# Two graph layers in split float32: the waits of TensorE moved from the slab to each of its three products

**Profiler page.** How to read it: one execution, slowest core, us unless ns; L and a number is a source line. 1 busy time by engine, 2 the same in 40 slices (tenths; PEclk the granted TensorE clock), 3 DMA queues, 4 the chain that set the end, 5 groups by cost and what they waited for, 6 DMA issues and landing times.

```text
span 2178.5 us, 27282 instructions
## 1 busy us (share of the span) xinstructions
PE 2164.9 (99%) x9820; PEld 1798.1 (83%) x9820; DVE 1662.8 (76%) x1744; ACT 1418.8 (65%) x1552; POOL 18.4 (1%) x40
## 2 busy tenths in 40 slices
PE   8999999999999999999999999999999999999999
PEld 7888888888888888888888888888888888888887
DVE  8998878786776765866878686777786777777799
ACT  8898776675665654655766565666675666656575
POOL 0000000000000000000000000000000000000000
PEclk9999999999999999999999999999999999999999
DMA  9998888686766665766877676767676767778795
GB/s 363 367 360 331 310 309 291 249 305 253 263 253 222 242 231 193 262 239 215 311 275 293 236 293 233 271 266 270 255 294 253 271 249 291 267 271 308 291 362 204
DMA packets 85122, 600.32 MB, mean 276 GB/s; under 512 B 9456, under 2 KB 9712, under 8 KB 14000
## 3 DMA queue, kind: packets, MB, share of 16 engines
q1 hardware_dynamic: 80352, 579.90, 71.8%
q0 software_dynamic: 4688, 19.34, 2.4%
HBM read 590.81 MB, written 8.39 MB: 275 GB/s over the span
## 4 chain that ended last, share of the span: by engine, by line
PE 95%; DVE 2%; ACT 1%; DMA 1%; issue 1%; SPq 0%; DVEq 0%; ACTq 0%
PE lead_acc L873 52%; PE side_acc L873 27%; PE work_ps L873 14%; PE work_ps L815 2%; DVE a_rest L634 1%; DMA a_ring<-in_adj_t 1%; ACT a_high L473 1%; PE side_acc L815 1%; DVE g_rest L638 0%; PE work_ps L808 0%; ACT h_all L430 0%; DVE stats L577 0%; PE lead_acc L889 0%; DVE mean_var L586 0%; DVE x_buf L627 0%
## 5 line engine op out<-in xcount | busy, mean ns | idle before, releaser
L634 DVE TENSOR_TENSOR a_rest<-a_ring,a_high 128x1024 fp32r<-128x1024 f32 x1104 | 1326.0, 1221 | 493.4 <-ACT a_high L473 481.7
L473 ACT ACTIVATE a_high<-a_ring 128x1024 fp32r<-128x1024 f32 x1104 | 1161.4, 1058 | 718.0 <-PE side_acc L873 596.8
L873 PE MATMUL lead_acc<-a_high,g_high 128*128 128x512 f32 x1738 | 540.3, 392 | 3.0 <-DVE g_rest L638 2.5
L873 PE MATMUL lead_acc<-a_rest,g_high 128*128 128x512 f32 x1738 | 535.8, 389 | 0.0
L873 PE MATMUL lead_acc<-a_high,g_rest 128*128 128x512 f32 x1738 | 535.2, 389 | 0.0
L873 PEld LDWEIGHTS lead_acc<-a_rest,g_high 128*128 128x128 f32 x1738 | 326.3, 188 | 68.3
L873 PEld LDWEIGHTS lead_acc<-a_high,g_rest 128*128 128x128 f32 x1738 | 326.3, 188 | 68.0
L873 PEld LDWEIGHTS lead_acc<-a_high,g_high 128*128 128x128 f32 x1738 | 322.4, 188 | 71.6 <-DVE a_rest L634 3.3
L873 PE MATMUL side_acc<-a_high,g_high 128*128 128x512 f32 x896 | 276.4, 390 | 1.4 <-DVE g_rest L638 1.4
L873 PE MATMUL side_acc<-a_high,g_rest 128*128 128x512 f32 x896 | 276.0, 389 | 0.0
L873 PE MATMUL side_acc<-a_rest,g_high 128*128 128x512 f32 x896 | 275.9, 389 | 0.0
(11 more groups left out here) (57 smaller groups left out, 466.0 us busy)
## 6 DMA issues: line engine op xcount, KB each, us to landing
a_ring<-in_adj_t SPq DMA_DIRECT2D x551, 1024.0 KB, 4.9
x_rows<-x_buf POOLq DMA_DIRECT2D x8, 512.0 KB, 5.3
h_all<-in_adj_t POOLq DMA_DIRECT2D x4, 1024.0 KB, 5.9
part<-in_x_rows POOLq DMA_DIRECT2D x7, 512.0 KB, 6.1
out_rows<-o_buf POOLq DMA_DIRECT2D x7, 512.0 KB, 4.0
h_all<-x_rows POOLq DMA_DIRECT2D x6, 512.0 KB, 3.5
a_ring<-in_adj_t SPq DMA_DIRECT2D x2, 512.0 KB, 5.4
part<-in_x_rows SPq DMA_DIRECT2D x2, 256.0 KB, 2.8
```

Source lines behind the costliest of these rows:

```text
L473: nc.scalar.activation(a_high[:, u % DEPTH], slab_of(blk, u), ACT.Copy).then_inc(high_ready, 1)
L634: rest = nc.vector.tensor_tensor(a_rest[:, u % DEPTH], slab_of(blk, u), a_high[:, u % DEPTH].bitcast(F32), ALU.subtract)
L873: mm = nc.tensor.matmul(acc[:, cols(half)], w[:, g, u], a[:, u % DEPTH, cols(half)], start=opens and u == 0 and (w, a) == (g_high, a_high) ...
```

**Timings so far.**

- time, median of 3 runs: 2180.39 us (2179.93 to 2180.75)
- profiled execution: its time, its span: 2180.3 us, 2178.5 us
- TensorE (PE) busy: 2164.9 us, 99%
- weight loads (PEld) busy: 1798.1 us, 83%
- VectorE (DVE) busy: 1662.8 us, 76%
- ScalarE (ACT) busy: 1418.8 us, 65%
- granted clock of TensorE: 1.00 throughout
- HBM traffic: 275 GB/s over the span
- chain that ended last: PE 95%, DVE 2%, ACT 1%, DMA 1%, issue 1%

**Task.**

```python
h = jnp.maximum(_layernorm(x, axis=-1), 0.0)
x = x + (h @ W_self.T + (adj @ h) @ W_neigh.T + b)
h = jnp.maximum(_layernorm(x, axis=-1), 0.0)
g = jax.nn.relu(adj @ (h @ W1) + b1)
g = jax.nn.relu(adj @ (g @ W2) + b2)
x = x + g
```

**Modification.** TensorE no longer waits for everything that a slab brings before its first matmul. Ahead of the first product it waits for `a_high` (and for `g_high` where rows are new), ahead of the second for `a_rest`, ahead of the third, where rows are new, for `g_rest`, which has a semaphore of its own. `rest_ready` is raised right after `a_rest` on every slab; the loads of the ring wait on it too. Where a slab serves two sums, each product is done for both sums before the next product begins. The number of matmuls and weight loads, and their shapes, stay the same.

```diff
@@ VectorE, split_block
                     dve.wait_ge(high_ready, blk.n * SLABS + (u + 1))
-                    rest = nc.vector.tensor_tensor(a_rest[:, u % DEPTH], slab_of(blk, u),
-                                                   a_high[:, u % DEPTH].bitcast(F32), ALU.subtract)
+                    nc.vector.tensor_tensor(a_rest[:, u % DEPTH], slab_of(blk, u),
+                                            a_high[:, u % DEPTH].bitcast(F32), ALU.subtract).then_inc(rest_ready, 1)
                     if u % HALF == 0 and splits_rows(blk):
                         dve.wait_ge(g_high_ready, rows_split(blk) * 2 + (u // HALF + 1))
-                        rest = nc.vector.tensor_tensor(
+                        nc.vector.tensor_tensor(
                             g_rest[:, a:b, u:u + HALF].rearrange("p g s f -> p g (s f)"),
                             h_all[:, a:b, bass.ds(blk.j * R + u * F, HALF * F)],
                             g_high[:, a:b, u:u + HALF].rearrange("p g s f -> p g (s f)").bitcast(F32),
-                            ALU.subtract)
-                    rest.then_inc(rest_ready, 1)
+                            ALU.subtract).then_inc(g_rest_ready, 1)
@@ TensorE
+            PRODUCTS = (g_high, a_high), (g_high, a_rest), (g_rest, a_high)
+
+            def wait_for(blk, u, w, a):
+
+                new_rows = u % HALF == 0 and splits_rows(blk)
+                if (w, a) == (g_high, a_high):
+                    pe.wait_ge(high_ready, blk.n * SLABS + (u + 1))
+                    if new_rows:
+                        pe.wait_ge(g_high_ready, rows_split(blk) * 2 + (u // HALF + 1))
+                elif a is a_rest:
+                    pe.wait_ge(rest_ready, blk.n * SLABS + (u + 1))
+                elif new_rows:
+                    pe.wait_ge(g_rest_ready, rows_split(blk) * 2 + (u // HALF + 1))
@@ TensorE, product_block
-                    pe.wait_ge(rest_ready, blk.n * SLABS + (u + 1))
-                    for g, acc, opens in accs:
-                        for w, a in ((g_high, a_high), (g_high, a_rest), (g_rest, a_high)):
+                    for w, a in PRODUCTS:
+                        wait_for(blk, u, w, a)
+                        for g, acc, opens in accs:
                             for half in range(HALVES):
                                 mm = nc.tensor.matmul(
                                     acc[:, cols(half)], w[:, g, u], a[:, u % DEPTH, cols(half)],
@@ TensorE, last_slabs
                     for u in range(SLABS - BY_HALVES, SLABS):
-                        if half == 0:
-                            pe.wait_ge(rest_ready, blk.n * SLABS + (u + 1))
-                        for w, a in ((g_high, a_high), (g_high, a_rest), (g_rest, a_high)):
+                        for w, a in PRODUCTS:
+                            if half == 0:
+                                wait_for(blk, u, w, a)
```

More of the change, by code:

```diff
@@ L249, in build @@
         g_high_ready = sem("g_high_ready")
+        g_rest_ready = sem("g_rest_ready")
         rest_ready = sem("rest_ready")
```

**After the run.** New time over old: 0.9982, so close to no change.

The changed kernel takes 2176.85 us (median of 22 runs, 2176.18 to 2179.92) against 2180.72 us (22 runs, 2179.92 to 2183.19). The ratio is 0.9982, with a 95% interval of 0.9976 to 0.9988: 3.9 us faster, where the forecast of 2178.9 us gave 1.5 us. The profiled executions differ by 4.1 us in their spans.

What follows compares the result with a forecast made beforehand. TensorE was taken to bound the kernel where the change acts. Savings of 0.88 us at 39 us and about 0.8 us at 1044 us gave 2180.4 - 1.7 = 2178.7 us, taken as 2178.9, between 2177.2 and 2182.0.

Steps and rivals of the forecast that it cites:

- TensorE bounds the kernel, and a fulfilled wait costs nothing: In steady stretches TensorE sets the pace, 0.227 us per matmul; the fulfilled wait at a slab's head has no visible cost.
- the way to slower that the prediction feared most: Added waits in each of 1104 slabs hold up weight preloading even when fulfilled: 12 us, 2192 us; chance of slower 0.13.
- Two waits lie on the path: Of TensorE's waits for g_rest, most fall in the first 39 us, gaining nothing; those at 39.44 and 1044.11 us count.
- The saving at 39 us: At the slab starting at 39.44 us, the first two products run while g_rest is made: 0.77 + 0.11 = 0.88 us saved.
- The saving at 1044 us: At 1044.11 us, 0.60 us idle, some 0.16 us hidden by overlap and a slow first pair: about 0.8 us.
- 0.2 us aside for loads: Loads filling the first 200 us may take a little of the gain: 2178.9 us taken instead of 2178.7.

**Why the forecast held in its mechanism and missed in its size.**

The forecast was 1.5 us faster, from 2180.4 to 2178.9 us; the change brought 3.9 us, 2180.72 to 2176.85. ("Stall" below is the time by which a pair of matmuls starts later than TensorE's steady pace of 0.227 us per matmul would let it; where two numbers are added, the second is the slow first pair behind the wait.)

The cause of the gain: VectorE makes `a_rest`, then on slabs with new rows `g_rest` (0.6 to 1.2 us), then the next slab's `a_rest`, one after the other. Before the change TensorE's first matmul of such a slab waited for the end of `g_rest`. Now its first product needs only ScalarE's copies, and its first two products, 0.91 us, cover `g_rest`, while the first product of each slab, 0.45 us, covers an `a_rest` that comes late behind it. With all waits of a slab put back at its head and all else of the change kept, the kernel took 2180.64 us, as the kernel before did in the same session (ratio 1.0000, interval 0.9991 to 1.0009); with only the order over two sums taken back it took 2176.89 us, ratio 0.9981, where the changed kernel has 0.9982. So the places of the waits are the cause of the gain: without them none of it is left.

**TensorE bounds the kernel, and a fulfilled wait costs nothing: right.** The pace of 0.227 us per matmul is the same before and after. With 6,132 fulfilled waits added to the kernel before it took 2180.72 us against 2180.64 (ratio 1.0001, interval 0.9992 to 1.0010), so the way to slower that the prediction feared most, 12 us for added waits that hold up weight loads, does not exist here. The Trainium skill, "TensorE: Matmul & The Clock Gate", section "Step-by-step: what each phase is for", says that TensorE pulls weight loads ahead of matmuls in flight. The trace agrees so far as it shows: a weight load of 0.19 us is hidden behind the matmuls where the wait was fulfilled, and after a late wait the first pair takes 0.70 to 0.74 instead of 0.62 us. The first pair behind the small products with the layer weights takes 0.71 us as well, in both kernels, so it is no part of the gain.

**"Two waits lie on the path": wrong, and this is the step that failed.** The prediction read the waits of TensorE for `g_rest` (2.5 us before `lead_acc` in six, 1.4 us before `side_acc` in two), put most of them into the first 39 us, where they cost nothing, and counted one at 39.44 and one at 1044.11 us. In fact only two of the eight, 0.8 us, lie in the first 39 us. Three of the six `lead_acc` waits lie later, at 213 (0.57 us), 1068 and 1633 us, and the second `side_acc` wait at 1032 us (kernel before):

```profile
1032.21 0.74 PE L873 MATMUL side_acc<-a_high,g_high 128*128 128x512 f32 x2 [0.80 <-DVE g_rest L638]
...
1068.12 0.70 PE L873 MATMUL lead_acc<-a_high,g_high 128*128 128x512 f32 x2 [0.17 <-DVE g_rest L638]
...
1633.48 0.70 PE L873 MATMUL lead_acc<-a_high,g_high 128*128 128x512 f32 x2 [0.33 <-DVE g_rest L638]
```

Those at 213, 1068 and 1633 us are followed by TensorE work at its steady pace, so they were on the path. The three cost 0.73 + 0.09, 0.33 + 0.09 and 0.49 + 0.09 us beyond the pace, 1.8 us that the sum did not hold, and all of it is gone after the change. The same list of waits, cut to stretches, would have shown them.

**Stalls under 0.16 us carry no idle time in the rows of the matmuls: missed as well.** A matmul lasts 0.39 us and the next one follows 0.23 us after its start, so 0.16 us of a stall are hidden by the overlap. In the kernel before, at the fifth slab of a block for `work_ps` (two rows of matmuls, and the weight load ahead of them):

```profile
1095.45 0.30 PEld L873 LDWEIGHTS work_ps<-a_high,g_high 128*128 128x128 f32 x2 [0.26 <-DVE g_rest L638]
1095.45 0.73 PE L873 MATMUL work_ps<-a_high,g_high 128*128 128x512 f32 x2
1096.02 0.62 PE L873 MATMUL work_ps<-a_rest,g_high 128*128 128x512 f32 x2
```

The pair takes 0.73 us and the next starts 0.57 us after it instead of 0.45, yet no idle time stands in its row, as the end of the preceding matmul overlaps it. There are six such places of 0.12 us, always where `g_rest` is due, and one of 0.19 us at 1621 us. They make 0.9 us, all gained. They show in a chain of waits as a block of 48 matmuls that takes 11.01 instead of 10.88 us. And they show in the row of the weight load just above, as at the steady pace one weight load ends before the next begins (0.19 us each, 0.23 us apart), so that a late one leaves a gap. The waits of the weight loads by line list exactly the six in the kernel before, and its page has the same 1.6 us:

```profile
PEld work_ps L873 <- DVE g_rest L638: 1.6, 6, 0.3
```

**The saving at 39 us, put at 0.88 us: right in kind, too large.** The changed kernel was 0.45 us ahead at 55 us. A load of `adj` on which its first slabs hang landed 0.23 us later in its trace (19.53 against 19.30 us), so 0.68 us is the saving counted from there. It is less than 0.88 because TensorE, with `g_rest` out of the way, then meets the next operand that VectorE has not finished (changed kernel):

```profile
39.05 0.73 PE L887 MATMUL lead_acc<-a_rest,g_high 128*128 128x512 f32 x2
39.66 0.73 PE L887 MATMUL lead_acc<-a_high,g_rest 128*128 128x512 f32 x2
40.23 0.63 PE L887 MATMUL lead_acc<-a_high,g_high 128*128 128x512 f32 x2
40.79 0.72 PE L887 MATMUL lead_acc<-a_rest,g_high 128*128 128x512 f32 x2
```

**The saving at 1044 us, put at 0.8 us: the number came out by luck, for the whole stretch and not for the one wait.** Between 1020 and 1058 us the change gained 0.75 us, though the stalls there before were two, at 1032 and 1044 us, 1.9 us together (0.96 + 0.13 and 0.77 + 0.09 us beyond the pace). After the change seven smaller stalls of 0.07 to 0.22 us stand there, 1.2 us in all: between 1040 and 1056 us VectorE is busy for 15.5 of 16 us in the changed kernel, and its work was not made shorter.

**Only one of two moved waits would not do.** With the wait for `g_rest` alone moved the kernel took 2178.50 us (against 2180.64, ratio 0.9989), about half of the gain; with that for `a_rest` alone 2181.08 us (against 2180.62, ratio 1.0003), none. Moving the wait for `g_rest` frees the slab with new rows, but the stall then comes back in part at its own `a_rest` and at the next slab, whose `a_rest` is made behind `g_rest`; moving the one for `a_rest` takes that up, and has nothing to take up while the other is missing. The split into halves by size is thus not a property of either wait.

The forecast also set 0.2 us aside for loads that might eat part of the gain in the first 200 us; between 55 and 198 us the lead stayed at 0.46 us, so nothing was lost there.

The sum, by stretches of the traces: 0.45 (start) + 0.77 (213 us) + 0.75 (1032 and 1044) + 0.59 (1068 and 1096) + 0.41 (three small ones by 1450) + 0.32 (1604 and 1621) + 0.71 (1633 and 1824) + 0.06 (the rest) = 4.06 us, against 4.1 us in the spans and 3.9 us in the medians. The prediction's own sum was 1.7 us: it lacked the 1.8 us of the three waits and the 0.9 us of the short stalls, and had some 0.4 us too much at the start.

**What to carry to other kernels.**

Where one engine makes several operands in turn for TensorE, a wait for each operand at the product that reads it cost nothing measurable here where it was fulfilled, and turns the first products of a step into cover for the last operands; move the waits for all late operands together, since a stall that is removed at one comes back at the next in the producer's queue. To size such a change, list every wait of the bounding engine with its time, ask for each whether that engine runs without a gap after it, read the waits of its weight loads as well as those of its matmuls, and compare start-to-start distances with the steady pace, since a stall shorter than the overlap of two matmuls shows no idle time in the matmul rows. A forecast from a total and two examples misses the rest.

**What the runs showed of the hardware beyond expectation.**

A wait that ends late cost TensorE its length and 0.08 to 0.12 us more: the first pair behind it takes 0.70 to 0.74 instead of 0.62 us, and its weight load (0.19 us) starts 0.00 to 0.03 us before it instead of 0.23. 6,132 fulfilled waits, with 3,066 instructions for them, cost 0.1 us in the medians, well inside the interval. And the landing of the early loads of `adj` moved between the profiled executions, one of each kernel: that of the second load on the chain of the first 20 us from 18.75 us (order over two sums taken back) to 19.78 us (only the wait for `g_rest` moved), with 19.30 us in the kernel before and 19.53 in the changed one, all of which issue the same first loads; the whole execution moves with it, so spans that differ by 0.5 us are compared only from behind that landing.
